# Extra bf16 products on TensorE in the first attention of a two-layer gated attention and expert kernel

### What is the reference?

```python
# x, ctx: (8, 256, 128), 16 heads of 8 features
def L0_xattn(query, key, value, Wq, bq, Wk, bk, Wv, bv, Wo, bo):
    Q, K, V = (split_heads(t @ W.T + b) for ...)
    scores = einsum('bhqd,bhkd->bhqk', Q, K) / sqrt(8)
    attn = softmax(scores, axis=-1)
    out = einsum('bhqk,bhkd->bhqd', attn, V)
    return merge_heads(out) @ Wo.T + bo

x = x + tanh(g_xattn[0]) * L0_xattn(layernorm(x), ctx, ctx, ...)
x = x + tanh(g_ffn[0]) * L0_ffn(layernorm(x), ...)      # routed experts, two iterations
x = x + tanh(g_xattn[1]) * L1_xattn(layernorm(x), ctx)  # one head, no weights
x = x + tanh(g_ffn[1]) * L1_ffn(layernorm(x), ...)      # top 2 of 8 gated experts
```

### Which lines change?

TensorE gets 126 additional matrix products, identity (128 x 128, bf16) times 256 columns of parts, accumulated into columns of PSUM that a later product overwrites with start=True, or that nothing reads. They are issued by a new function keep_busy: two ahead of each of the 12 pairs of the lead; in batches 1 to 6 ahead of scores_by_query, by the table FILL with h as the key; one after each of the heads 8 to 12 of batch 6; and one after each head of batch 7, into bank 0. Three waits come with them: parts_ready ahead of the lead, x1_ready at h = 0 of batches 2 to 6, and max_done for all pairs at h = 0 of batch 7.

```diff
+FILL = {0: 3, 2: 1, 4: 1, 6: 1, 8: 4, 10: 3, 12: 2}
...
+            def keep_busy(dst, times, first=False):
+                for _ in range(times):
+                    nc.tensor.matmul(dst, identb[:], parts[:, 0, 0, 0, 0:S], start=first, stop=False, skip_group_check=True)
...
             pe.wait_ge(stacks_in[0], 64)
+            pe.wait_ge(parts_ready, 1)
             for n in range(LEAD):
+                keep_busy(o[n % 2][:, S:2 * S], 2, True)
                 scores_by_query(n // PAIRS, n % PAIRS)
...
                             if n % (BC * PAIRS) == 0:
                                 pe.wait_ge(stacks_in[n // (BC * PAIRS)], 64)
+                            if b and h in FILL:
+                                if h == 0 and b >= 2:
+                                    pe.wait_ge(x1_ready, b - 1)
+                                keep_busy(o[b % 2][:, S:2 * S], FILL[h])
                             scores_by_query(n // PAIRS, n % PAIRS)
+                    if b == B - 2 and 8 <= h <= 12:
+                        keep_busy(o[b % 2][:, S:2 * S], 1)
+                    if b == B - 1:
+                        if h == 0:
+                            pe.wait_ge(max_done, PAIRS * B)
+                        keep_busy(bank[0][:, 0:S], 1, True)
                     if h % 4 == 1 and h > 4:
                         weigh_values(b, h // 4 - 1)
```

### What does the profiler show before the change?

The page is one execution under the profiler, slowest core; times in us unless marked ns, Lnnn a source line. Parts: engine busy times, 40 slices in busy tenths (PEclk is TensorE's granted clock), DMA queues, the critical chain, the costliest instruction groups (busy, mean ns, idle before and its releaser), DMA issues.

```text
span 716.7 us, 9544 instructions
## 1 busy us (share of the span) xinstructions
PE 568.7 (79%) x3162; PEld 339.4 (47%) x3172; DVE 426.1 (59%) x1018; ACT 302.3 (42%) x622; POOL 174.1 (24%) x186
## 2 busy tenths in 40 slices
PE   3526887887866989999999999986853489999990
PEld 2302343443334324444444444444753378989990
DVE  3957687776226576777534765776676223444443
ACT  1602555456534755445444424433521144444440
POOL 2373001010040092000670000002057613323331
PEclk9955698679567999999999999999885579999995
DMA  7598950000059100000000000041001279999966
GB/s 236 148 186 176 178 65 2 2 2 3 1 190 338 56 1 0 0 1 0 0 1 0 0 1 0 2 128 3 1 23 49 93 216 301 305 295 294 330 228 183
DMA packets 53240, 72.36 MB, mean 101 GB/s; under 512 B 11244, under 2 KB 41268, under 8 KB 52772
## 3 DMA queue, kind: packets, MB, share of 16 engines
q1 hardware_dynamic: 50200, 66.81, 33.1%
q0 software_dynamic: 2272, 4.69, 1.9%
q10 hardware_dynamic: 720, 0.27, 0.2%
HBM read 59.59 MB, written 22.08 MB: 114 GB/s over the span
## 4 chain that ended last, share of the span: by engine, by line
PE 52%; DVE 15%; DMA 12%; SPq 6%; POOL 6%; issue 6%; ACT 4%; POOLq 0%; ACTq 0%; DVEq 0%
PE psum L1408 19%; PE psum L1291 5%; DVE negmax L854 5%; DMA wb<-in_wall_dram 4%; PE psum L1278 3%; DMA sorted_y<-yb,xb 3%; POOL hidden L604 3%; PE psum L1397 3%; PE psum L1405 2%; PE psum L1399 2%; POOL sorted_x L617 2%; PE psum L1581 2%; DMA ks<-stacked 2%; ACT probs L661 1%; DMA x<-in_x_dram 1%
## 5 line engine op out<-in xcount | busy, mean ns | idle before, releaser
L1408 PE MATMUL psum<-hidden,ew 128*128 128x512 f32 x320 | 143.8, 592 | 0.5
L661 ACT ACTIVATE probs<-psum 128x512 f32<-128x512 f32 x128 | 70.3, 595 | 62.1 <-PE psum L1278 61.4
L854 DVE TENSOR_REDUCE negmax<-psum 128x4 f32<-128x1024 f32 x64 | 76.5, 1217 | 32.8 <-PE psum L1255 32.7
L1408 PEld LDWEIGHTS psum<-hidden,ew 128*128 128x128 f32 x320 | 60.7, 190 | 71.8 <-issue 70.7
L1213 DVE SCALAR_TENSOR_TENSOR gated<-psum,wb,silu_g 128x128 f32<-128x128 f32 x156 | 43.9, 344 | 76.3 <-ACT silu_g L790 63.7
L1581 PE MATMUL psum<-xbT,wb 128*128 128x128 f32 x624 | 80.0, 283 | 6.4 <-DMA wb<-in_wall_dram 6.4
L1581 PEld LDWEIGHTS psum<-xbT,wb 128*128 128x128 f32 x624 | 75.3, 197 | 8.9 <-DMA wb<-in_wall_dram 8.7
L604 POOL TENSOR_TENSOR hidden<-unmasked,chosen 128x512 f32<-128x512 f32 x32 | 48.7, 1541 | 111.2 <-ACT unmasked L697 110.2
L790 ACT ACTIVATE silu_g<-psum,wb 128x128 f32<-128x128 f32 x156 | 44.6, 368 | 66.7 <-PE psum L1581 66.5
L1278 PE MATMUL psum<-qs,ks 50*128 50x256 bf16 x256 | 52.1, 325 | 18.1 <-ACT probs L661 14.7
L1255 PE MATMUL psum<-ks,qs 48*128 48x256 bf16 x256 | 44.5, 338 | 26.2 <-DMA ks<-stacked 14.3
(11 more groups left out here) (221 smaller groups left out, 888.2 us busy)
## 6 DMA issues: line engine op xcount, KB each, us to landing
wb<-in_wall_dram SPq DMA_DIRECT2D x39, 516.0 KB, 4.5
wb<-in_wall_dram SPq DMA_DIRECT2D x39, 256.0 KB, 4.7
sorted_x<-in_slots_dram SPq DMA_DIRECT2D x1, 9815.0 KB, 33.1
stacked<-parts SPq DMA_DIRECT2D x8, 384.0 KB, 5.0
qs<-stacked SPq DMA_DIRECT2D x8, 384.0 KB, 7.4
ks<-stacked SPq DMA_DIRECT2D x8, 384.0 KB, 9.2
xb<-sorted_x SPq DMA_DIRECT2D x39, 65.0 KB, 3.5
ctxT<-in_ctxT_dram SPq DMA_DIRECT2D x2, 1024.0 KB, 7.1
```

Source lines behind the costliest of these rows:

```text
L661: nc.scalar.activation(probs[:, g % 2, h % 4, :, :], s2[n % 2].rearrange("p (k q) -> p k q", k=2), ACT.Exp, scale=float(HD) ** -0.5).then_ ...
L854: nc.vector.tensor_reduce(negmax[:, p].rearrange("p h q -> p (h q)"), psum[:, i:i + 2, :].rearrange("p h (q k) -> p (h q) k", q=2), AX.X, ...
L1408: last = nc.tensor.matmul(dst, ew2[:, j, cols], hidden[:, k - 1, j, c, :], start=False, stop=(j == 3))
```

### How long did it take before?

| | us |
|---|---|
| median of 3 runs | 714.66 (712.56 to 715.51) |
| the profiled execution | 718.81 |
| its span, first to last instruction | 716.7 |
| TensorE matmul busy in the span | 568.7 (79%) |
| VectorE busy | 426.1 (59%) |
| ScalarE busy | 302.3 (42%) |
| mean granted clock of TensorE, of full speed | 0.872 |

### What happened to the run time?

Change in run time: -0.62%.

| | before | changed |
|---|---|---|
| median of 10 runs, us | 713.18 (711.44 to 715.51) | 708.42 (704.53 to 712.93) |
| ratio, 95% interval | | 0.9938 (0.9911 to 0.9965) |
| profiled execution and its span, us | 718.81, 716.7 | 707.94, 706.1 |
| mean granted clock of the span | 0.872 | 0.908 |

The forecast was 707.0 with a range of 701 to 716. Ratios and intervals go by the fast executions alone, so they are not quotients of the medians, and the profiled executions of before (718.81 us) and of half_height (726.13 us) are slow ones, over 1.5% longer than the fastest of their kernel. The change makes the kernel faster by 0.6 to 1.0%.

What follows compares the result with a forecast made beforehand. The granted clock, falling to 1.2 GHz in the first attention, was taken as the bound: 13.4 us gained by holding it less 4.5 us for the products, -8.9 us from 718.81, taken as 707.0 for the median, range 701 to 716.

Steps and rivals of the forecast that it cites:

- The picture of the falls: First attention: TensorE pauses just before the granted clock falls to 0.50; the products fill those places and hold 2.4 GHz.
- The total: Whole kernel: 4.5 us of cost less 13.4 us of clock gain, -8.9 us on the profiled execution.
- the steps: Held-clock gains: batch 1 1.3 us, batch 4 2.35, batches 3 and 5 4.1, batch 7 4.5; less the products' cost.
- Batch 7 and the end: Batch 7 takes 12.7 us at 2.4 GHz plus 0.5 us for fillers; last value product and surroundings gain 1.2 us.
- The price: Fillers cost 0.7 us in each of batches 1 to 5; 4.5 us together with lead and batches 6 and 7.
- The term that was too small: One filler each at h = 2 and 4: 0.12 us on the path at h = 2, hidden at h = 4.
- Batches with layer norm: Batches 3 and 5, with layer norm on VectorE, take 16.0 us at 2.4 GHz before fillers: 4.1 us gained.
- the first rival: Clock holds in part: falls in batches 3, 5 and 7 stay, their pauses being longest; 715 us, chance 0.22.
- The better rival: Lead's products raise the clock early, so batch 0 too runs at 2.4 GHz; 702 to 703.5 us, chance 0.12.
- the base: Profiled execution of 718.81 us, 4.15 us above the median of 714.66; the median goes to 705.8 or 709.9, taken as 707.0.
- The slower rival: Products don't move the clock and fillers go on the path at 1.2 GHz; 8.2 us slower, 723 us, chance 0.11.

Runs made afterwards that it cites:

- half_height: Changed kernel with its 126 products over 48 rows of the array in place of 128: 0.9995 of before.
- ends_only: Kernel before with only the 5 products at the end of batch 6 and the 16 of batch 7: 0.9974 of before.
- before_again: Kernel before, unchanged, run and profiled a second time: 0.9999 of before, 713.9 us of span.
- h8_ends: Changed kernel with only the four products at h = 8 in batches 1 to 5 and those of batches 6 and 7: 703.49 us, 0.9843.
- table_only: Kernel before with only the products of the table FILL in batches 1 to 6, none in the lead or at the end: 0.9992 of before.
- no_lead: Changed kernel without the 24 products of the lead: median 711.85 us, 0.9980 of before.
- after_again: Changed kernel itself, measured again in a second series: 705.99 against 714.58 us, 0.9896.
- lead_only: Kernel before with only the 24 products of the lead: 0.9982 of before.
- h8_seven: Changed kernel with seven products at h = 8 and those of batches 6 and 7, none in the lead or at other places: 0.9850 of before.

### Why was the prediction right, and where it was off?

- **The direction, and that the products hold the clock, are shown.** The granted clock from 60 to 205 us went from 0.75 to 0.92 (0.78 in the second profile of before). In the four profiles without the table the clock fell three or four times in batches 1 to 5, in the nine with products at h = 8 at most once; half_height, with four falls, is the exception. ends_only shows that 21 products alone turn batch 7 from 17.23 to 13.26 us.
- **The picture of the falls** is only in part borne out. In the first profile of before the falls of batches 1, 3, 4 and 5 came within 2.3 us behind a wait of 1.1 to 1.4 us for VectorE at h = 8. But such waits in batch 2 there (1.21 us) and in batches 1 and 2 of before_again brought none, and batch 7 fell with no wait above 0.77 us in the 7 us ahead of it. The longest of these waits, in batch 4 of before:

```profile
139.35 0.40 PE L1255 MATMUL psum<-ks,qs 48*128 48x256 bf16 x4 [1.41 <-DVE negmax L854]
```

  What decides whether a wait brings a fall is open.
- **The total agrees in part by luck.** The forecast for the profiled execution was -8.9 us; the first attention became 8.7 us shorter (140.13 to 131.45). But batches 1 to 7 gave 6.1 us where the steps give 7.9, and batch 0 gave 1.4 us that were not in the sum; the end gave its 1.2 us.
- **Batch 7 and the end.** 12.7 + 0.5 = 13.2 us was forecast, 13.26 measured. From the last mark to the last residual before took 203.57 - 197.43 = 6.14 us and the changed kernel 194.29 - 189.32 = 4.97: 1.2 us gained, as forecast.
- **The price.** 0.7 us a batch was forecast; it is 0.8 to 0.9 us. By places: h = 2 and 4 cost 0.27 us (0.12 forecast), h = 10 and 12 0.50 (0.43), h = 0 0.09 (0.15), and h = 8 nothing (14.67 us in h8_ends), as forecast. The term that was too small is that of h = 2 and 4. Batch 6 paid 0.8 us in place of 0.4.
- **Batches with layer norm.** At a held clock they take 16.92 us in the changed kernel, and 155.77 - 139.71 = 16.06 us in h8_ends; 16.7 and 16.0 were the steps.
- **Batch 5** kept its fall, as the first rival had it for batches 3, 5 and 7; in batches 3 and 7 the clock held. The rival's reason, a pause that is too long, is not borne out: the clock fell behind a wait of 0.92 us at h = 9, and the same wait stands in batch 3 of this profile (at 119.92 us) and in batch 5 of table_only, where the clock held. First the changed kernel, then table_only:

```profile
152.41 0.23 PE L1267 MATMUL psum<-identb,max_parts 128*16 128x128 bf16 x1 [0.92 <-DVE max_parts L867]
```

```profile
154.00 0.22 PE L1267 MATMUL psum<-identb,max_parts 128*16 128x128 bf16 x1 [0.92 <-DVE max_parts L867]
```

  no_lead and after_again fell in batch 5 too, and once more in batch 6.
- **Batch 0.** Its clock came up near 74 us in place of 83 us, ahead of the first product of batch 1; from its first key scores to the first mark it took 16.3 in place of 17.7 us. The better rival gave that to the lead; the traces of lead_only and no_lead speak against it.
- **The step that was mis-sized is the base.** The sum was made against one execution (clock 0.872, 4.1 us above the median), and I took 7.7 us of its 8.9 for the median. The first series measured 4.8 us, near the other end named there (4.75 us, if the excess lies in clock falls of this stage); the second 8.6 us between medians of 714.58 and 705.99. The profile of before_again speaks for falls in this stage, as its batches 1 to 5 took 80.9 us in place of 85.0. It does not settle it: that execution was itself 4.5 us above the median of its ten, and what the profiled spans hold outside of the first attention ranges from 570.1 us (h8_seven) to 577.9 us (before_again), though neither has an added product there. What a held clock is worth depends on how often it falls without help, and one trace doesn't tell that.
- **The slower rival** fell: at a held clock the fillers' price is 0.8 to 0.9 us a batch, and the clock was held. Of the argument against it, that only the fillers use the whole array, project (128*128) is an exception.

### What carries over to other kernels?

Put work that only keeps TensorE busy where the timeline shows it waiting for another engine, and what is queued behind has to wait too: there it cost nothing, and 4 products at one wait of a batch did as much for the clock as 15 at seven places. Between products that run side by side in different rows of the array a full-height product parts them: the same 15 products cost a batch 0.9 us over 128 rows and 0.2 us over 48. Whether 48 rows hold the clock is open. Where the granted clock varies between executions, take more than one trace before a gain is read from one of them.

### What was not expected of the hardware?

- Dense work did not raise the clock at once: in the lead with its fillers TensorE was busy 4.90 of 5 us and stayed at 0.50, and batch 0 ran 6 to 20 us at 1.2 GHz before the clock came up, at a time that varied from 69 to 83 us between executions of kernels that compute the same up to there.
- The clock that fell in batch 6 or at the start of batch 7 stayed down for most or all of batch 7 in every profile of a kernel without fillers at the end (four of them), although TensorE was busy 4.32 of 5 us there; with one product behind each head batch 7 ran at 1.00 in all profiles but that of half height, also in the two (no_lead, after_again) where the clock had fallen for some 3 us in batch 6.
